# Columns without use: 5120 ahead of the first matmul, and more in every slot of a recurrent kernel

**Profile.** How to read it: one execution, slowest core, us unless ns; L and a number is a source line. 1 busy time by engine, 2 the same in 40 slices (tenths; PEclk the granted TensorE clock), 3 DMA queues, 4 the chain that set the end, 5 groups by cost and what they waited for, 6 DMA issues and landing times.

```text
span 475.7 us, 10380 instructions
## 1 busy us (share of the span) xinstructions
PE 470.1 (99%) x4480; PEld 436.7 (92%) x4480; DVE 108.4 (23%) x556; ACT 118.9 (25%) x672; POOL 1.1 (0%) x15
## 2 busy tenths in 40 slices
PE   7999999999999999999999999999999999999997
PEld 6889999999999999999999999999999999999996
DVE  2542122121222212122121221212222121221214
ACT  3542222122222222222122222222222222221222
POOL 0000000000000000000000000000000000000000
PEclk9999999999999999999999999999999999999999
DMA  8000000000000000000000000000000000000000
GB/s 310 34 1 2 1 4 1 4 1 2 3 1 5 1 1 4 1 5 1 0 4 2 4 1 4 2 1 3 1 4 2 1 5 1 4 1 1 3 1 9
DMA packets 4365, 5.25 MB, mean 11 GB/s; under 512 B 2656, under 2 KB 2912, under 8 KB 4320
## 3 DMA queue, kind: packets, MB, share of 16 engines
q1 hardware_dynamic: 4176, 4.53, 2.8%
q10 hardware_dynamic: 144, 0.07, 0.1%
HBM read 4.07 MB, written 0.52 MB: 10 GB/s over the span
## 4 chain that ended last, share of the span: by engine, by line
PE 99%; DMA 0%; DVE 0%; issue 0%; ACT 0%
PE pre L473 33%; PE spare L480 31%; PE z L506 13%; PE y L516 13%; PE pre L462 4%; PE mask L538 2%; PE z L529 1%; PE z L488 1%; DMA head_x_sb<-in_head_x_dram 0%; PE z L549 0%; PE z L530 0%; PE y L491 0%; PE pre L559 0%; PE pre L480 0%; DVE y_sb L410 0%
## 5 line engine op out<-in xcount | busy, mean ns | idle before, releaser
L473 PEld LDWEIGHTS pre<-state,head_h_sb 128*128 128x128 f32 x1022 | 261.8, 316 | 16.4
L473 PE MATMUL pre<-state,head_h_sb 128*128 128x2 f32 x1022 | 260.3, 324 | 0.0
L480 PE MATMUL spare<-busy 128*128 128x256 f16 (+2 forms) x764 | 230.6, 370 | 0.0
L256 ACT ACTIVATE state<-pre 128x2 f32<-128x2 f32 x512 | 88.2, 172 | 347.0 <-PE pre L473 347.0
L480 PEld LDWEIGHTS spare<-busy 128*128 128x128 f16 x764 | 98.2, 143 | 11.0
L506 PEld LDWEIGHTS z<-hm_hi,W_pair 128*128 128x128 f16 x768 | 70.2, 153 | 0.1
L516 PEld LDWEIGHTS y<-gm_hi,W_pair 128*128 128x128 f16 x768 | 68.9, 150 | 0.0
L516 PE MATMUL y<-gm_hi,W_pair 128*128 128x64 f16 x768 | 68.1, 234 | 0.0
L506 PE MATMUL z<-hm_hi,W_pair 128*128 128x64 f16 x768 | 65.3, 234 | 0.0
L320 DVE CUSTOM_DVE_ANT_0 g_lo<-g,g_hi 128x64 f16<-128x64 f32 x48 | 10.8, 225 | 152.2 <-ACT g L281 152.2
L516 PE MATMUL y<-gm_lo,W_pair 128*128 128x64 f16 x384 | 38.5, 234 | 0.0
(11 more groups left out here) (62 smaller groups left out, 163.9 us busy)
## 6 DMA issues: line engine op xcount, KB each, us to landing
W_sb<-in_W_dram SPq DMA_DIRECT2D x3, 512.0 KB, 5.0
W_sb<-in_W_dram SPq DMA_DIRECT2D x6, 256.0 KB, 6.2
out_dram<-y_sb SPq DMA_DIRECT2D x16, 32.0 KB, 1.5
x_sb<-in_xT_dram SPq DMA_DIRECT2D x1, 480.0 KB, 7.2
b_sb<-in_bias_dram SPq DMA_DIRECT2D x1, 256.0 KB, 7.3
head_x_sb<-in_head_x_dram SPq DMA_DIRECT2D x1, 96.0 KB, 2.3
head_h_sb<-in_head_h_dram ACTq DMA_DIRECT2D x1, 65.0 KB, 2.5
small_sb<-in_small_dram SPq DMA_DIRECT2D x1, 8.0 KB, 7.0
```

The costliest lines, as they stand in the source:

```text
L256: nc.scalar.activation(state[:, q, s, :], pre[:, q, s * B:(s + 1) * B], ACT.Tanh).then_inc(s_ready, 1)
L473: nc.tensor.matmul(pre[:, q, s * B:(s + 1) * B], Wh_sb, last, start=False, stop=True, skip_group_check=True).then_inc(summed, 1)
L480: nc.tensor.matmul(bank[:, 2 * N:2 * N + n], busy[:, 0, :], stream[:, 0:n], start=True, stop=True)
```

**Starting point.**

- measured time: 477.36 us (477.07 to 477.66, 3 runs)
- the profiled execution: 477.51 us, of which the span is 475.7 us
- PE busy: 470.1 us (99%), 4480 matmuls
- ACT busy: 118.9 us (25%)
- DVE busy: 108.4 us (23%)
- ACT waits for the state product (L473): 347.0 us in 512 waits
- mean granted clock: 1.000

**Task.**

```python
xp = einsum('bld,de->ble', x, Wx)
h  = tanh(xt + h @ Wh)                 # 512 steps, one after the other
router_logits = hs @ Wr + br           # 8 experts
onehot = one_hot(argmax(router_logits))
g = gelu(einsum('bsd,edh->bseh', hs, W1) + b1)   # exact gelu, 128 -> 384
y = einsum('bseh,ehd->bsed', g, W2) + b2         # 384 -> 128
out = x + einsum('bsed,bse->bsd', y, onehot)
```

**Patch.** The tile `busy`, which is the weight and the stream of the fill, is set to ones by a memset instead of being cast from Wh; it no longer waits for a load. TensorE waits for it first, runs 5120 columns of fill (20 matmuls of 256 columns), and only then waits for the first input. The fill of the slots grows: from 576 to 768 or 384 to 512 columns where the expert layer has no passes yet, from 128 to 256 in slots with an input projection (384 to 448 in the last chunk), and from 256 to 384 or, behind seven passes, to 320 elsewhere.

```diff
 def fill_behind(c, s):
 
     if c == 0:
-        return 384 if s in S_XP0 else 576
+        return 512 if s in S_XP0 else 768
     if s < S_MM:
-        return 384 if s in (S_MASK, S_MASK + 1) else 576
+        return 512 if s in (S_MASK, S_MASK + 1) else 768
     if s in S_XP:
-        return 128 if c < LAST else 384
-    return 256
-
-
-FILL_ROUTING, FILL_MASKING = 2048, 512
+        return 256 if c < LAST else 448
+    return 384 if ROOM[s] < 7 else 320
+
+
+FILL_FIRST, FILL_ROUTING, FILL_MASKING = 5120, 2048, 512
...
+            nc.vector.memset(busy[:, :, :], 1.0).then_inc(busy_ready, 1)
             nc.vector.memset(table[:, :], 0.0).then_inc(table_zeroed, 1)
-            dve.wait_ge(head_h_loaded, 16)
-            nc.vector.tensor_copy(busy[:, :, :], Wh_sb.rearrange("p (i d) -> p i d", i=1).to_broadcast([D, 2, D]))\
-              .then_inc(busy_ready, 1)
...
+            pe.wait_ge(busy_ready, 1)
+            keep_busy(spare, FILL_FIRST)
             pe.wait_ge(head_x_loaded, 16)
             nc.tensor.matmul(pre[:, 0, 0:N], Wx_sb, x_of(0), start=True, stop=True)
             for s in range(C):
                 step(s, 0, s)
-                if s == 0:
-                    pe.wait_ge(busy_ready, 1)
```

**After the run.** Run time went down by 26.3%.

The kernel after took 351.72 us (351.41 to 351.8, 3 runs) against 477.36 us before. The ratio is 0.7366, 95% interval 0.735 to 0.7383. The profiled execution has a span of 349.7 us.

What follows compares the result with a forecast made beforehand. The prediction took a chain of 512 steps of 0.88 us, paced by TensorE's fp32 state product at 1.2 GHz, as the bound. 123 us less, plus a few us in projection slots, minus 2.2 us gave about 352 us, range 332 to 430.

Steps and rivals of the forecast that it cites:

- the lower clock in spite of a printed 1.00: Whole kernel before: TensorE runs at 1.2 GHz until its last microseconds, read from about 0.21 us per matmul of 256 columns.
- the size of an ordinary step: First weight load to tanh: about 0.43 of 0.65 us scales with the clock, so a step falls to about 0.65 us.
- the gain over all steps: All 512 steps: 0.24 us less each, 123 us, plus a few us in slots with input projections.
- the price of the opening: Before the first step: twenty added matmuls move the first product from 3.11 to near 5.3 us, 2.2 us later.
- which part does what: Opening and slots: 5120 columns ahead raise the clock to 2.4 GHz before the first step; added slot columns keep it there.
- what the columns cost if the clock stays down: Slots at 1.2 GHz: each added column costs 0.83 ns, 0.1 to 0.16 us a slot, some 55 us in all.
- the other side: All slots: the clock stays at or falls back to 1.2 GHz and added columns cost time, 534 us; chance of slower 0.22.

**Why the prediction was right, and which steps missed.**

**The main cause.** The kernel before ran TensorE at 1.2 GHz until its last microseconds. The kernel after runs it at 2.4 GHz from about 3.9 us to the end, because the slots (one slot is one of the 512 steps) now hold more matmul columns. This shortens the fp32 state product on which every step waits. An ordinary step took 0.88 us in the first chunk of 32 slots and 0.85 us in an expert slot, which also holds passes of the expert layer; both now take 0.645 us. The time went from 477.36 to 351.72 us. With the larger slot fills alone, and nothing ahead of the first matmul, the median was 353.88 us. With the 5120 columns ahead of the first matmul alone it was 476.98 us. One execution of the kernel with the slot fills alone shows both levels in one instruction stream: steps of 0.88 us, and of 0.99 and 1.04 us in expert slots, up to 103 us, and 0.645 us after that.

**Right: the lower clock in spite of a printed 1.00.** The forecast read the clock from the pace: eight matmuls of 256 columns in 1.89 us, which is 0.21 us from start to start once the 0.40 us of the last one is taken off. The run with the columns ahead alone settled it. After its recorded fall to 0.50 it executed 58 matmuls between 20 and 30 us, as the kernel before did in the same stretch under a printed 1.00. The Trainium skill, in "TensorE: Matmul & The Clock Gate", section "Part 1: The HAM clock gate", describes two levels, 1.2 GHz by default and 2.4 GHz once activity releases it. The paces of 0.21 us before and 0.11 us after for 256 columns agree. The Trainium skill, on the same page under "Seeing it yourself", warns that the clock events of a trace have been observed to be unreliable. That fits the 1.00 printed here over a stretch at the lower pace.

**Right: the size of an ordinary step.** The forecast took 0.43 of the 0.65 us from the first weight load to the tanh as scaling with the clock, which gave a step near 0.65 us. Measured from the weight load at 5.48 us to the tanh at 5.90 us it is 0.42 us, so 0.23 us went away, and the step is 0.645 us.

**Right in sum by luck: the gain over all steps.** The forecast took 0.24 us off each of the 512 steps, 123 us, and added a few us (by its total 4 to 5) for the slots with input projections. The steps gave 125.9 us, but not in these parts. The 314 expert slots gained only 0.20 us each, from 0.85 to 0.645 us, 12 us less than by the forecast. The slots with a projection gained 0.43 us (1.13 to 0.70 us in the later chunks) and the routing slots 0.49 us (1.23 to 0.74 us), together about 15 us more than at 0.24 us. So the expert slots were taken 12 us too high and the other slots, with a few us counted for them, some 10 us too low, and the two nearly cancelled.

**Missed: the price of the opening.** The forecast had all twenty opening matmuls at the lower pace, the first product near 5.3 us and 2.2 us lost. In the kernel after the product started at 4.71 us, since the clock rose within the opening, and the first tanh came only 1.11 us later than before. That depends on the execution: in two kernels with the same opening and the old fill in chunk 0, all twenty ran at the lower pace, the product started at 5.45 us and the first tanh came 2.2 us later than before, as forecast. The forecast also had no term for the tail behind the last step, which became 1.21 us shorter, as it runs at the higher clock from its start (eight fill matmuls took 1.05 instead of 1.89 us). Together these made the forecast about 2 us too long, and the slightly too large gain over the steps took most of that back.

**Missed: which part does what.** The forecast said that the columns ahead raise the clock and those in the slots keep it up. The slots do both. With half the columns ahead the clock rose only at 10.2 us, among the steps, and the time was 351.9 us. Without any it rose too, at 103 us in one execution; five executions took 351.16 to 383.0 us, where the full change gave 351.41 to 351.8 us over three. In all five profiled executions with the full 5120 columns ahead it rose between 3.9 and 7.2 us. So the opening buys an early rise, not the gain. Why the rise came so late in one execution is open.

**Missed: what the columns cost if the clock stays down.** The forecast priced every added column at 0.83 ns on the path and came to 534 us, on the ground that the fill already lasts until the state arrives. In the first chunk 192 added columns cost nothing at 1.2 GHz: the step stayed at 0.88 us, since they streamed while the weights of the state product were loaded, a load that started no later. In expert slots they held that load back and cost more than forecast: 0.14 us instead of 0.11 us for 128 columns behind six passes, and 0.19 us instead of 0.05 us for 64 behind seven. With the larger fill in the expert slots alone, and the clock down from 14 us on, the kernel took 525.46 us. So the other side existed and was dear, as forecast, but all of it came from the expert slots.

**The columns that count.** With the larger fill in chunk 0 and the first seven slots of each chunk, and the old fill in the expert slots, the median was 352.38 us. With the larger fill in the expert slots and the old one elsewhere it was 525.46 us. In both kernels that kept the old 576 columns in chunk 0 the clock rose and was lost again there, at 10.1 and 14 us.

**What to carry to other kernels.**

Take TensorE's clock from the pace of equal matmuls (here 0.21 us or 0.11 us for 256 columns) before believing a printed clock. Where a chain of small matmuls waits on another engine, matmuls without use in the waiting time can be worth far more than they cost, if the sparsest stretch of the chain is filled as well: with 576 columns a step instead of 768 a raised clock was lost again within 3 to 7 us. Columns that hold back the next product are paid in full, or more, if the clock stays low (525.46 us here), so test them apart, and look at single executions: a median of 352.38 us hid one that took 409.28 us and ran nearly half of its steps slow.

**What the runs showed of the hardware that was not expected.**

- The clock can fall while TensorE is never idle by the profile: in the kernel with the columns ahead alone PE was busy 2.00 of 2.00 us in the stretches on both sides of the fall at 10.1 us, and its weight loads waited 0.19 us a step. The Trainium skill, "TensorE: Matmul & The Clock Gate", section "HAM oscillation — how this bites in real kernels", ties the loss of the clock to waits in which TensorE idles; here it was lost in steps whose only gaps are the short waits for a state, and the measurement decides.
- The same program can see the clock rise at different times. Without the opening columns five executions took 351.16 to 383.0 us, and in the longest the clock stayed at 1.2 GHz for 103 us.
- Once up, the clock could hold in the expert slots with their old 256 columns of fill behind six or seven passes: it did in three executions of five. In one of 354.71 us the mean granted clock was 0.985, and in the longest (409.28 us) it first fell near 104 us.
- Every rise seen in a later chunk than the first came just behind the chunk's first seven slots, which have no passes of the expert layer and, in these kernels, up to 768 columns of fill: at 103.7 us with the slot fills alone, at 148.6, 172.5 and 339.8 us in the execution of 409.28 us. With the old fill in these slots and the larger one in the expert slots it did not rise between 60 and 510 us. What in these slots raises it no run here separates.
- Adding columns at the low clock can leave the step unchanged: 576 and 768 columns both gave 0.88 us. The weight loads of the state product started 0.22 us after the tanh in both, and the added columns streamed beside them.
